# A decoder kernel of six blocks: half of the tiles of eight layer norms move from VectorE to ScalarE, and the orders of all engines are redone

**Trace summary.** The page is one execution under the profiler, slowest core; times in us unless marked ns, Lnnn a source line. Parts: engine busy times, 40 slices in busy tenths (PEclk is TensorE's granted clock), DMA queues, the critical chain, the costliest instruction groups (busy, mean ns, idle before and its releaser), DMA issues.

```text
span 244.9 us, 5259 instructions
## 1 busy us (share of the span) xinstructions
PE 232.4 (95%) x1887; PEld 152.2 (62%) x1887; DVE 174.2 (71%) x575; ACT 141.9 (58%) x291; POOL 79.1 (32%) x137
## 2 busy tenths in 40 slices
PE   8998699999999999999998899999889999999995
PEld 8656477773545757566675433478666577468685
DVE  4475699983968664525623999799875888768995
ACT  0864699974455748847583464873457522734350
POOL 4897930010030346556966130184620000000000
PEclk9999999999999999999999999999999999999999
DMA  4888970405900000000000000000000000000003
GB/s 134 186 186 248 280 210 12 134 3 158 316 5 3 3 0 0 4 0 0 0 3 1 0 1 0 3 3 3 3 1 4 0 0 0 3 1 0 3 0 86
DMA packets 22342, 12.22 MB, mean 50 GB/s; under 512 B 11320, under 2 KB 21309, under 8 KB 22317
## 3 DMA queue, kind: packets, MB, share of 16 engines
q1 hardware_dynamic: 21277, 11.53, 17.0%
q0 software_dynamic: 80, 0.20, 0.7%
q10 hardware_dynamic: 960, 0.16, 0.4%
HBM read 8.74 MB, written 3.15 MB: 49 GB/s over the span
## 4 chain that ended last, share of the span: by engine, by line
PE 75%; DVE 9%; DMA 7%; ACT 5%; issue 2%; POOL 1%; SPq 0%; DVEq 0%; ACTq 0%
PE bank L1091 11%; PE bank L1103 10%; PE bank L726 6%; PE bank L987 5%; PE bank L968 5%; PE bank L955 5%; PE bank L721 3%; PE bank L1026 3%; PE bank L684 3%; PE bank L666 3%; DMA V<-q_scratch 3%; PE bank L1077 2%; PE bank L1007 2%; DMA q_scratch<-QKVT 2%; PE bank L748 1%
## 5 line engine op out<-in xcount | busy, mean ns | idle before, releaser
L548 POOL TENSOR_TENSOR X<-X,att 128x128 f32<-128x128 f32 x72 | 30.8, 461 | 29.2 <-ACT att L1554 29.2
L472 POOL TENSOR_TENSOR rs<-rs,halves 128x4 f32<-128x4 f32 x14 | 14.3, 1024 | 58.7 <-DVE rs L1856 55.6
L1091 PE MATMUL bank<-XT,Wb 128*128 128x512 f32 x64 | 30.0, 599 | 0.7 <-ACT XT L1422 0.7
L1586 ACT ACTIVATE att<-bank 128x512 f32<-128x512 f32 x32 | 18.3, 600 | 16.5 <-PE bank L1091 16.3
L1103 PE MATMUL bank<-Wb,att 128*128 128x128 f32 x224 | 27.3, 277 | 0.0
L1103 PEld LDWEIGHTS bank<-Wb,att 128*128 128x128 f32 x224 | 26.2, 192 | 1.8 <-issue 1.1
L2017 DVE SCALAR_TENSOR_TENSOR att<-bank,cols,att 128x512 f32<-128x512 f32 x18 | 13.5, 750 | 18.9 <-ACT att L1543 7.0
L1554 ACT ACTIVATE att<-bank,comb 128x128 f32<-128x128 f32 x72 | 20.1, 381 | 4.5 <-PE bank L987 4.5
L987 PEld LDWEIGHTS bank<-W2a,att 128*128 128x128 f32 x144 | 18.0, 191 | 6.4 <-issue 5.0
L1543 ACT ACTIVATE att<-bank,cols 128x512 f32<-128x512 f32 x18 | 12.6, 699 | 12.9 <-DVE att L2017 9.6
L987 PE MATMUL bank<-W2a,att 128*128 128x128 f32 x144 | 18.9, 277 | 0.5 <-DVE att L2017 0.4
(11 more groups left out here) (229 smaller groups left out, 455.3 us busy)
## 6 DMA issues: line engine op xcount, KB each, us to landing
o_scratch<-big SPq DMA_DIRECT2D x2, 512.0 KB, 2.8
Wb<-in_L_ffn_W SPq DMA_DIRECT2D x1, 1024.0 KB, 5.2
Wb<-in_L_ffn_W SPq DMA_DIRECT2D x8, 128.0 KB, 4.1
X<-in_x SPq DMA_DIRECT2D x2, 256.0 KB, 3.1
k_scratch<-QKVT SPq DMA_DIRECT2D x1, 512.0 KB, 3.9
q_scratch<-QKVT SPq DMA_DIRECT2D x1, 512.0 KB, 4.7
Wb<-k_scratch SPq DMA_DIRECT2D x1, 512.0 KB, 4.8
v_scratch<-QKVT SPq DMA_DIRECT2D x1, 512.0 KB, 6.0
```

The costliest lines, as they stand in the source:

```text
L472: nc.gpsimd.tensor_tensor(rs[:, 0, cut], rs[:, 1, cut], halves[:, :], ALU.pow).then_inc(l_root[h], 1)
L548: nc.gpsimd.tensor_tensor(X[:, h * HT + t, :], X[:, h * HT + t, :], part0[:, i % 2, t, :], ALU.add).then_inc(f_acc, 1)
L1091: mm(bank[i % 4][:, :], W1b[:, e, f * P:(f + 1) * P], XT[:, half(h)], start=True, stop=True).then_inc(m_up, 1)
L1586: AF(hid[:, e % 2, f, half(h)], bank[i % 4][:, :], ACT.Gelu).then_inc(m_gelu, 1)
```

**Timings so far.**

- time, median of 3 runs: 246.21 us (245.59 to 247.32)
- time of the profiled execution: 246.69 us
- its span, first to last instruction: 244.9 us
- TensorE matmul busy: 232.4 us (95%)
- VectorE busy: 174.2 us (71%)
- ScalarE busy: 141.9 us (58%)
- GpSimd busy: 79.1 us (32%)
- granted TensorE clock, mean: 0.999
- chain that ended last: PE 75%, DVE 9%, DMA 7%, ACT 5%, issue 2%, POOL 1%

**Computes.**

```python
def _layernorm(x, axis=-1, eps=1e-05):
    m = jnp.mean(x, axis=axis, keepdims=True)
    v = jnp.var(x, axis=axis, keepdims=True)
    return (x - m) / jnp.sqrt(v + eps)

x = x + attention(_layernorm(x), ...)           # norm 0
x = x + cross_attention(_layernorm(x), ctx)     # norm 1
x = x + expert_ffn(_layernorm(x), ...)          # norm 2: 8 experts and a shared one, top 2
x = x + state_space(_layernorm(x), A, B, C)     # norm 3: with a norm of its own inside
x = x + masked_cross_attention(_layernorm(x), ctx)  # norm 4
x = x + routed_ffn(_layernorm(x), Wg, W1, W2)   # norm 5: capacity routing
```

**Change tried.** For eight of the twelve half norms, listed in SHARED as (norm, half), VectorE applies the first two tiles, and ScalarE the last two, as scale times x plus bias. The bias is the negated mean times the root: VectorE makes the negated mean (`minus`), and GpSimd multiplies (`shift`) behind its root. The other four half norms, (0,0), (0,1), (2,1) and (3,0), stay on VectorE. Waits that counted norm tiles count by the new helpers. Beside this the steps in the streams of all engines but SyncE are put into a new order; three stretches of that are shown.

```diff
         halves = sb("halves", [P, HT])
+        shift = sb("shift", [P, NT])
+        minus = sb("minus", [P, NT])
...
+        SHARED = ((1, 0), (1, 1), (2, 0), (3, 1), (4, 0), (4, 1), (5, 0), (5, 1))
+
+        def norms_shared(n, h):
+            return sum(1 for m, g in SHARED if g == h and m < n)
+
+        def norm_count(k, h):
+            return k + 1 + norms_shared(k if k < 5 else k - 1, h)
+
+        def wait_norm(eng, n, h, t):
+            taken = norms_shared(n, h)
+            here = (n, h) in SHARED
+            dve_tiles = HT * n - 2 * taken + (min(t, 1) if here else t) + 1
+            eng.wait_ge(xn_ready[h], dve_tiles)
+            if here and t >= 2:
+                eng.wait_ge(xn_act[h], 2 * taken + t - 1)
...
             def root(k, h):
                 cut = tiles(h)
-                pool.wait_ge(l_var[h], k + 1)
+                pool.wait_ge(l_var[h], norm_count(k, h))
                 nc.gpsimd.tensor_tensor(rs[:, 0, cut], rs[:, 1, cut], halves[:, :], ALU.pow).then_inc(l_root[h], 1)
+                if k != 4 and (k if k < 4 else k - 1, h) in SHARED:
+                    pool.wait_ge(l_root[h], norm_count(k, h))
+                    pool.wait_ge(l_var[h], norm_count(k, h) + 1)
+                    nc.gpsimd.tensor_tensor(shift[:, cut], minus[:, cut], rs[:, 0, cut], ALU.mult).then_inc(l_root[h], 1)
...
                 for t in range(HT):
-                    pe.wait_ge(xn_ready[h], HT * n + t + 1)
+                    wait_norm(pe, n, h, t)
                     last = nc.tensor.transpose(bank[b][:, t * P:(t + 1) * P], XN[:, h * HT + t, :], ident[:, :])
...
+            refill()
             transpose_xn(0, 0, 0)
-            refill()
             transpose_xn(0, 1, 1)
             product(0, 0)
             columns()
...
             product(0, 1)
             product(1, 1)
             ssm_operands()
+            context(0)
             product(0, 2)
+            context(1)
             product(1, 2)
...
             fold_weights()
+            keys_values1(3)
             weigh_values(7)
-            keys_values1(3)
+            transpose_xn(1, 0, 7)
             keys_values1(4)
-            transpose_xn(1, 0, 7)
+            cross0_q(0)
             keys_values1(5)
-            cross0_q(0)
+            cross0_scores(0)
             keys_values1(6)
...
+            def ln_apply(n, h):
+                act.wait_ge(l_root[h], norm_count(n if n < 4 else n + 1, h) + 1)
+                act.wait_ge(xt_psum[h], n)
+                for t in range(h * HT + 2, (h + 1) * HT):
+                    AF(XN[:, t, :], X[:, t, :], ACT.Identity, bias=shift[:, t:t + 1], scale=rs[:, 0, t:t + 1]
+                       ).then_inc(xn_act[h], 1)
...
-            keys_values1(1)
+            keys_values1(3)
+            ln_apply(1, 0)
             values_out(7)
             copy_xt(1, 0, 7)
...
+                if (n, h) in SHARED:
+                    V.tensor_scalar(minus[:, cut], mv[:, cut, 0], -1.0, None, ALU.mult).then_inc(l_var[h], 1)
 
             def ln_apply(n, h):
-                dve.wait_ge(l_root[h], n + 1 if n < 4 else n + 2)
+                dve.wait_ge(l_root[h], norm_count(n if n < 4 else n + 1, h))
                 if n >= 1:
                     dve.wait_ge(xt_ready[h], n)
-                for t in range(h * HT, (h + 1) * HT):
+                for t in range(h * HT, h * HT + (2 if (n, h) in SHARED else HT)):
                     V.tensor_scalar(XN[:, t, :], X[:, t, :], mv[:, t, 0:1], rs[:, 0, t:t + 1], ALU.subtract, ALU.mult
...
+            heads()
             ln_moments(0, 0)
             ln_moments(0, 1)
             ln_apply(0, 0)
...
             project(0)
             project(1)
             mask_context()
-            cross0_v()
-            heads()
             widen_keys(2)
             widen_keys(3)
             widen_queries()
+            cross0_v()
```

More of the change, by code:

```diff
@@ L230, in decoder_kernel @@
         l_root = pair_of("l_root")
+        xn_act = pair_of("xn_act")
         xt_psum = pair_of("xt_psum")
@@ L567, in _ @@
             add_part(0, 0, 1)
+            root(2, 1)
             add_part(0, 0, 2)
             add_part(0, 0, 3)
-            root(2, 1)
             add_part(0, 1, 0)
@@ L603, in _ @@
             add_part(1, 0, 0)
+            root(3, 0)
             add_part(1, 0, 1)
@@ L612, in _ @@
             add_part(1, 2, 1)
-            root(3, 0)
             add_part(1, 2, 2)
@@ L646, in _ @@
             weigh_probs(1)
+            weigh_probs(2)
             add_bias(0)
-            add_bias(1)
-            weigh_probs(2)
             weigh_probs(3)
             weigh_probs(4)
+            add_bias(1)
             weigh_probs(5)
@@ L1161, in _ @@
             power(4)
+            keys0(0)
             power(5)
-            keys0(0)
             keys0(1)
-            power(6)
             scores(0)
             scores(1)
+            power(6)
+            transpose_values(0)
             transpose_probs(0)
-            transpose_values(0)
             scores(2)
@@ L1221, in _ @@
             keys_values1(13)
+            transpose_xn(1, 1, 6)
             keys_values1(14)
-            transpose_xn(1, 1, 6)
             transpose_xn(2, 0, 7)
@@ L1227, in _ @@
             cross0_scores(1)
+            up0_first(0, 0)
+            up0_first(0, 1)
             up0_third(0, 0)
             up0_third(0, 1)
-            up0_first(0, 0)
-            up0_first(0, 1)
             cross0_transpose(1)
@@ L1236, in _ @@
             up0_third(0, 2)
+            up0_first(0, 3)
             down0(0, 0)
+            down0(0, 1)
+            up0_first(0, 4)
+            down0(0, 2)
             up0_third(0, 3)
[L1239 to L1242, removed]
             up0_third(0, 4)
+            transpose_xn(2, 1, 7)
             up0_first(0, 5)
+            up0_first(0, 6)
             up0_third(0, 5)
-            transpose_xn(2, 1, 7)
+            up0_third(0, 6)
             down0(0, 3)
-            up0_first(0, 6)
-            up0_first(0, 7)
             down0(0, 4)
             gate(1)
-            up0_third(0, 6)
+            up0_first(0, 7)
             up0_third(0, 7)
             down0(0, 5)
+            up0_third(0, 8)
+            up0_first(0, 8)
+            up0_first(1, 0)
             down0(0, 6)
-            up0_first(0, 8)
-            up0_third(0, 8)
-            up0_first(1, 0)
             down0(0, 7)
             up0_third(1, 0)
+            up0_first(1, 1)
             gate_transpose(1)
             down0(0, 8)
-            up0_first(1, 1)
+            up0_first(1, 2)
             up0_third(1, 1)
+            down0(1, 0)
             up0_third(1, 2)
-            down0(1, 0)
-            up0_first(1, 2)
+            up0_third(1, 3)
             up0_first(1, 3)
             down0(1, 1)
-            up0_third(1, 3)
+            up0_first(1, 4)
+            up0_first(1, 5)
+            up0_third(1, 4)
+            up0_third(1, 5)
             down0(1, 2)
[L1272 to L1275, removed]
             down0(1, 3)
-            down0(1, 4)
             up0_first(1, 6)
-            up0_first(1, 7)
             up0_third(1, 6)
             transpose_xn(3, 0, 7)
+            up0_first(1, 7)
+            down0(1, 4)
+            down0(1, 5)
             up0_third(1, 7)
-            down0(1, 5)
+            inject(0)
             up0_first(1, 8)
+            up0_third(1, 8)
             down0(1, 6)
+            widen(0, 0)
             down0(1, 7)
-            up0_third(1, 8)
-            inject(0)
             down0(1, 8)
-            widen(0, 0)
             widen(0, 1)
@@ L1295, in _ @@
             keys_values1(16)
+            keys_values1(17)
             transpose_xn(3, 1, 6)
-            keys_values1(17)
+            keys_values1(18)
             inject(1)
@@ L1301, in _ @@
             widen(1, 2)
-            keys_values1(18)
+            keys_values1(19)
             read_out(1)
-            keys_values1(19)
             keys_values1(20)
@@ L1319, in _ @@
             scores1(1)
+            scores1(2)
             queries1(1, 0)
             queries1(1, 1)
-            scores1(2)
-            scores1(3)
             queries1(1, 2)
             queries1(1, 3)
+            scores1(3)
             transpose_probs1(0)
+            scores1(4)
             transpose_probs1(1)
-            scores1(4)
+            outputs1(0)
+            outputs1(1)
+            transpose_probs1(2)
             scores1(5)
-            outputs1(0)
-            transpose_probs1(2)
-            outputs1(1)
             scores1(6)
@@ L1358, in _ @@
             up1(1, 0, 1)
+            up1(1, 1, 1)
             count(1)
-            up1(1, 1, 1)
+            down1(0, 1)
+            count(2)
+            down1(1, 0)
+            count(3)
+            down1(1, 1)
+            count(4)
             up1(2, 0, 0)
-            count(2)
-            down1(0, 1)
-            count(3)
             up1(2, 1, 0)
             up1(2, 0, 1)
-            count(4)
-            down1(1, 0)
             count(5)
```

(138 more changed lines are left out.)

29 lines of the change are left out of this document (10 added, 19 removed).

**Predicted.** TensorE, busy 232.4 of 244.9 us, was taken as the bound. About 0.6 us from VectorE and 0.8 us from the new orders, less 0.6 us for ScalarE's later copies, gave 0.8 us off 246.2: 245.4 us, range 242.6 to 248.2.

**After the run.** The edit cost 1.3% of the run time.

The changed kernel takes 250.19 us (median of 6 runs, 248.78 to 251.14) where the kernel before took 246.76 us (6 runs): the ratio is 1.0133, with a 95% interval of 1.0103 to 1.0163. It is slower by 3.4 us. One execution of a later kernel ran long at TensorE's lower clock (256.75 us) and is left out of that kernel's median and ratio.

The account below looks back on a forecast made before the run.

Parts of the forecast that it names:

- The new orders bring 0.8 us: Across the engines' step lists: new orders put work in front of some of TensorE's other small waits, gaining about 0.8 us.
- ScalarE's later copies cost 0.6 us: On ScalarE: its copies come later in the changed kernel, which takes 0.6 us off the gain.
- Two tiles and the extra operation take 1.1 to 1.8 us behind the root: Shared half norms: ScalarE's two tiles (0.76 us) behind a further GpSimd operation, together 1.1 to 1.8 us; before, 1.2 us.
- VectorE being free sooner brings 0.6 us: On VectorE: some 0.4 us less work per shared half norm, 3.4 us over eight, of which about 0.6 us is gained.
- All to be won lies in TensorE's 12.5 idle us: On TensorE: no matmul goes away, so any gain lies in its 12.5 us idle, partly first load and tail.
- The strongest way to the other side: ScalarE stands in order at its eight places, 248.6 us: ScalarE waits for root and shift at eight places; 0.3 us each reaching TensorE gives near 248.6 us; no own chance given.

**Why the prediction was wrong.**

I predicted 245.4 us, range 242.6 to 248.2, no clear change; it is 250.19 us. The main cause of the measured outcome is the new order of steps from the begin to the cross-attention that follows the first attention: with three pieces of it put back in the full change (the begin up to the first probabilities, the end of the first attention, and the place of one cross-attention transpose) the kernel took 248.01 us, 2.2 of the 3.4 us less. When only runs at TensorE's full clock are compared, the change costs 2.4 us and these pieces 1.0 us of it (249.01 to 247.99 us); the rest of the 2.2 us is that the clock fell in 3 of 6 runs of the one and in 1 of 12 of the other. The second cause is ScalarE's share of the last norm: with that norm whole on VectorE as well the kernel took 247.54 us, a further 0.5 us. About 0.8 us of the 3.4 stay unassigned. In the profiled execution with the three pieces put back, 0.64 us is lost before the first matmul of the expert gate (72.81 against 72.17 us). The same orders without any sharing come there no earlier (73.04 us), so that part is not the sharing's; which moved step makes it isn't shown.

- *The new orders bring 0.8 us.* This step failed, and with the wrong sign. I took it that an order which fills small waits helps, and followed none of the moved steps. The new orders without any sharing cost 0.96% (249.23 us). Three places are named by traces. In the first half TensorE transposed the attention's sums, whose load is issued last, ahead of its outputs, and stood 0.64 us for their DMA. The last values of the attention went out behind ScalarE's norm tiles and other steps, so that the second store of the attention's results was issued at 57.96 in place of 54.53 us, and TensorE stood 0.77 us for what came back. A transpose of the cross-attention was put ahead of the sums and outputs, and stood 0.83 us for VectorE as soon as the store was in time again. In the full change, putting back the begin alone gave 249.32 us, but no gain when runs at the full clock are compared (249.24 against 249.01 us), and the end alone gave 250.63 us: the next wait in the row took over. All three together gave 248.01 us; the third by itself wasn't tried. Without sharing the same three bring less, 249.23 to 248.31 us. Of what is left there, 0.5 us lies between the gate and the routed experts (108.91 against 108.39 us), where TensorE stood 0.30 us twice for VectorE.
- *ScalarE's later copies cost 0.6 us.* The mechanism is right, but its size depends on the order. In the old order the sharing alone cost 1.09% (249.53 us), and giving just ScalarE's tiles back to VectorE, with the two added small operations kept, took that to a ratio of 1.0000. In the full change nothing of it is seen between the gate and the routed experts (108.41 us, against 109.66 us with the sharing alone and 108.39 us before); what is left is the last norm's 0.5 us.
- *Two tiles and the extra operation take 1.1 to 1.8 us behind the root.* In the changed kernel it took 1.2 to 1.7 us at all eight, so the range held, but by parts that were mis-sized both ways. The GpSimd operation took 0.20 us, not up to 1.02. A ScalarE tile took 0.48 us, not 0.38: I sized it by an operation that reads PSUM and has one value per partition (a scale), while this one reads SBUF and has two (scale and bias); which of these makes the difference wasn't tried. And I left out what ScalarE does first. With the sharing alone its tiles at one norm were done 1.9 us after the root, and for 0.72 us of that shift was ready while ScalarE stood for, and then made, a copy that its list has ahead.
- *VectorE being free sooner brings 0.6 us.* VectorE did lose 3.6 us of work (3.4 forecast) and ScalarE gained 6.5 (6.1 forecast). The gain is there, but only with the new orders. In the profiled executions with the three pieces put back, the kernel with sharing was 0.23 us faster up to the gate and 0.51 us faster from there to the routed experts than the one without (108.40 against 108.91 us), and both of the 0.30 us waits for VectorE were gone. The last norm takes 0.54 us of that back. In the old order no gain showed: sharing alone is slower than the kernel before in all three stages. ScalarE's two tiles ended 0.1 to 1.1 us behind VectorE's two at all eight norms of the changed kernel.
- *All to be won lies in TensorE's 12.5 idle us.* True as a bound on the gain, useless as one on the loss: its busy time grew from 232.4 to 235.9 us with the same matmuls. The Trainium skill says in Perfetto Trace Analysis, section Tensor Engine Instruction (MATMUL, LD_WEIGHTS), that TensorE's end times are estimated and not observed. The trace fits: at the last norm of the changed kernel four transposes are recorded as 1.20 us of work, and as 0.65 us with that norm whole on VectorE.
- *The strongest way to the other side: ScalarE stands in order at its eight places, 248.6 us.* It named what the sharing costs when alone and nearly its price (2.8 us against 2.4), but as a steady 0.3 us at each place, while in the changed kernel one place, the last norm, is seen to cost, with 0.5 us. And the orders weren't among the ways to lose.

**What to carry to other kernels.**

Half of a short operation on a second engine need not end sooner when that engine works through its own list in order: compare when each half *ends*, behind what that engine does just before it, and not the sums of busy time. A reordered list is a change of its own: follow each moved step to what it waits for, above all steps that turn data which has just come back by DMA, and measure order and rewrite apart. A rewrite's price also depends on the order around it: the same sharing cost 2.8 us in the old order and nothing in the new one with the three pieces put back (248.01 against 248.31 us without it). When putting one piece back gains nothing, look for the wait that took its place before acquitting the piece.

**What the runs showed of the hardware.**

TensorE's granted clock fell in some executions of every version, and I hadn't counted on it. In the profiled execution of the changed kernel TensorE stood for 2.09 us before the scores, and then ran for some 3.4 us at the lower of its two levels, 1.2 instead of 2.4 GHz. TensorE in this kernel, stretch, length, busy, granted clock:

```profile
24.00:26.00 2.00, 0.17 (x2) 1.00 0.63 215
26.00:28.00 2.00, 1.74 (x8) 0.52 1.03 345
28.00:30.00 2.00, 2.00 (x13) 0.62 1.12 294
30.00:32.00 2.00, 1.97 (x18) 1.00 1.16 294
```

The first eight matmuls recorded of the scores took 2.08 us in place of 1.13. The wait alone doesn't decide it: the new orders alone stood 2.1 us at the same place in their profiled execution and kept the full clock. Of 60 runs of the kernel before, 13 had a mean clock below 0.998, and their median was 248.06 us against 246.58 us of the others; of the changed kernel's six runs three had it, at 250.91 against 249.01 us. By runs at the full clock alone the change costs 2.4 us of its 3.4; the other 1.0 us is that the fall came in half of its runs rather than a fifth, and six runs are few for such a share. All runs counted together say more: where the first attention has its old order the clock fell in 20 of 110 runs, and where all or part of it is new, in 13 of 31. So the new order comes with a more frequent fall; that the longer wait before the scores is the reason is a guess, as with the begin alone put back it was 0.95 us and with the old order it was 2.08 us in one profiled execution.

The clock also fell behind the 0.83 us wait for VectorE's probabilities. In the full change with the end of the attention put back, TensorE stood there up to 63.14 us, and then:

```profile
64.00:66.00 2.00, 2.00 (x20) 0.74 1.18 318
66.00:68.00 2.00, 2.00 (x8) 0.50 1.11 265
```

It was at full clock again before 70 us. In the one execution of 256.75 us, of the new orders alone with begin and end put back, the clock fell behind the same wait and stayed at the lower level until about 82 us.
